# Attention's end handed over per 128 tokens, last weight pieces split inside the attention, expert planes weighed in place, 13 down products turned

## The diff under test

Signals: the end of the attention (division, turn, copy, Wo product, turn of the last norm) now signals per tile of 128 tokens, with a PSUM bank per tile. The high halves of the last three pieces of the split expert weights are written by VectorE, not ScalarE, and their place in the order moves into the attention. GpSimd takes eight early planes. Planes 4 to 6 have their gate and up products ahead of the turn of the expert weights. Every plane has a home of its own and is weighed in place, in a step `weigh` apart from `down`; the shared plane is used without a copy. Planes 0 to 12 have a down product with the weight matrix held in TensorE and the plane streamed, so the sum comes out turned; ScalarE copies it out, and a product with the identity adds it back to the four other planes. The end is added and stored per tile, by two transfers in place of one.

```diff
-FU_SLOTS = 8
-EARLY = 7
+EARLY = 8
+BY_WEIGHT = 13
+BY_VECTOR = 9
...
-    late.attn/10 late.attn/11 ... late.attn/16 late.attn/17
-    late.wo_first late.attn/18 set.split/10 set.split/11 late.wo set.spin/8 late.no_norm set.split/12 late.z_norm late.z_turn
+    set.split/10 late.attn/10 late.attn/11 late.attn/12 set.split/11 late.attn/13 late.attn/14 set.split/12
+    late.attn/15 late.attn/16 late.attn/17
+    late.wo_first late.attn/18 late.wo set.spin/8 late.no_norm late.z_norm late.z_turn
     late.route late.pick/0 late.gate_up/0 late.pick/1 late.gate_up/1 late.gate_up/2 late.gate_up/3 late.pick/2
-    late.pick/3 late.comb1_turn late.gate_up/4 late.down/0 late.gate_up/5 late.down/1 ...
-    late.gate_up/14 late.down/12 late.gate_up/15 late.down/13 late.gate_up/16 late.down/14 late.down/15 late.down/16
-    late.down/17 late.ffn_back
+    late.pick/3 late.gate_up/4 late.gate_up/5 late.gate_up/6 late.comb1_turn late.gate_up/7 late.weigh/0
+    late.gate_up/8 late.weigh/1 late.down/0 late.gate_up/9 late.weigh/2 late.down/1 ...
+    late.gate_up/16 late.weigh/9 late.down/8 late.weigh/10 late.down/9 late.weigh/11 late.down/10 late.weigh/12
+    late.down/11 late.weigh/13 late.down/12 late.weigh/14 late.weigh/15 late.turned late.down/13 late.ffn_back
...
# TensorE
             def turn_group(g):
-                pe.wait_ge(arow_ready, g + 1)
                 if g > 0:
                     pe.wait_ge(aT_ready, g)
-                for q in range(PAIRS // GROUPS):
-                    for t in range(NT):
+                for t in range(NT):
+                    pe.wait_ge(arow_ready, g * NT + t + 1)
+                    for q in range(PAIRS // GROUPS):
                         at = (g * PAIRS // GROUPS + q) * P
-                        last = nc.tensor.transpose(both(OUT_TURN, q)[:, tile(t)], arow[:, t, at:at + P], ident)
-                last.then_inc(aT_psum, 1)
+                        last = nc.tensor.transpose(out_turn(g, t, q), arow[:, t, at:at + P], ident)
+                    last.then_inc(aT_psum, 1)
             def output_product(g):
-                pe.wait_ge(aT_ready, g + 1)
                 n = PAIRS // GROUPS
                 for t in range(NT):
+                    pe.wait_ge(aT_ready, 1 + (t + 1 if g == GROUPS - 1 else 0))
                     for q in range(g * n, (g + 1) * n):
-                        last = mm(bank(0, TR)[:, tile(t)], aT[:, q, tile(t)], W("Wo", q), start=(t + q == 0),
-                                  stop=(t == NT - 1 and q == PAIRS - 1))
-                return last
+                        last = mm(WO_PS[t][:, 0:P], aT[:, q, tile(t)], W("Wo", q), start=(q == 0), stop=(q == PAIRS - 1))
+                    if g == GROUPS - 1:
+                        last.then_inc(prod_psum[LATE], 1)
...
+                elif name == "weigh":
+                    if k == 0:
+                        pe.wait_ge(combT_ready, 1)
+                    if k >= 2:
+                        pe.wait_ge(act_ready, k - 1)
+                    mm(one(WEIGHT_PS[k % 2]), sel1[:, tile(k)], comb1T[:, :], start=True, stop=True).then_inc(w1_psum, 1)
+                elif name == "down" and k < BY_WEIGHT:
+                    pe.wait_ge(act_ready, k + 1)
+                    mm(one(FFN_T), W("downT", k), fu(k), start=(k == 0), stop=(k == BY_WEIGHT - 1)).then_inc(ffn_psum, 1)
                 elif name == "down":
-                    ...
-                        for t in range(NT):
-                            last = mm(FFN_PS[:, tile(t)], fa[:, p % 3, tile(t)],
-                                      W("downT", p) if p < EP else W("sh_downT"),
-                                      start=(p + t == 0), stop=(p == PLANES - 1 and t == NT - 1))
-                        last.then_inc(ffn_psum, 1)
+                    pe.wait_ge(*gated_plane(PLANES - 1))
+                    for t in range(NT):
+                        for p in [PLANES - 1] + list(range(BY_WEIGHT, EP)):
+                            if t == 0 and p < EP:
+                                pe.wait_ge(act_ready, p + 1)
+                            mm(FFN_PS[t][:, 0:P], fu(p)[:, tile(t)], W("downT", p) if p < EP else W("sh_downT"),
+                               start=(p == PLANES - 1), stop=False)
+                        if t == 0:
+                            pe.wait_ge(yT_ready, 1)
+                        mm(FFN_PS[t][:, 0:P], yT[:, tile(t)], ident, start=False, stop=True).then_inc(ffn_rows, 1)
# ScalarE
+                elif name == "turned":
+                    act.wait_ge(ffn_psum, BY_WEIGHT)
+                    copy(yT, one(FFN_T)).then_inc(yT_ready, 1)
# VectorE
+                elif name == "split" and piece >= BY_VECTOR:
+                    dve.wait_ge(slab_in[IN_G], 16)
+                    dve.wait_ge(low_done_g, piece - FIRST_G)
+                    v.tensor_scalar(piece16(piece, 0), W(PIECES[piece][0]), WS, None, ALU.mult).then_inc(high_dve, 1)
...
                     for t in range(NT):
-                        last = v.reciprocal(den[:, g, t, :], heads_of[t][:, :, D1])
+                        if t == 0:
+                            dve.wait_ge(pv_first, g + 1)
+                        else:
+                            dve.wait_ge(pv_done, GROUP_END[g])
+                        then(v.reciprocal(den[:, g, t, :], heads_of[t][:, :, D1]))
+                        v.tensor_tensor(heads(arow[:, t, g * HG * D1:(g + 1) * HG * D1]), heads_of[t][:, :, 0:D1],
+                                        den[:, g, t, :].unsqueeze(2).broadcast_to([P, HG, D1]), ALU.mult)\
+                            .then_inc(arow_ready, 1)
...
-                        ins = v.tensor_tensor(fa[:, k % 3, :], one(WEIGHT_PS[k % 2]), fu[:, k % FU_SLOTS, :], ALU.mult)
-                    else:
-                        ins = v.tensor_copy(fa[:, k % 3, :], fu[:, k % FU_SLOTS, :])
+                    v.tensor_tensor(fu(k), one(WEIGHT_PS[k % 2]), fu(k), ALU.mult).then_inc(act_ready, 1)
                 elif name == "ffn_back":
-                    dve.wait_ge(ffn_psum, PLANES)
-                    v.tensor_tensor(Y[:, :], FFN_PS[:, 0:SH], X[:, LATE, :], ALU.add).then_inc(y_ready, 1)
+                    for t in range(NT):
+                        dve.wait_ge(ffn_rows, t + 1)
+                        v.tensor_tensor(Y[:, tile(t)], FFN_PS[t][:, 0:P], X[:, LATE, tile(t)], ALU.add)\
+                            .then_inc(y_ready, 1)
```

More of the change, by code:

```diff
@@ L125 @@
     other.v_rows late.attn/6 set.split/9 other.k_turn/0 other.k_turn/1 late.attn/7 late.attn/8 late.attn/9
-    late.attn/10 late.attn/11 late.attn/12 late.attn/13 late.attn/14 late.attn/15 late.attn/16 late.attn/17
-    late.wo_first late.attn/18 set.split/10 set.split/11 late.wo set.spin/8 late.no_norm set.split/12 late.z_norm late.z_turn
+    set.split/10 late.attn/10 late.attn/11 late.attn/12 set.split/11 late.attn/13 late.attn/14 set.split/12
+    late.attn/15 late.attn/16 late.attn/17
+    late.wo_first late.attn/18 late.wo set.spin/8 late.no_norm late.z_norm late.z_turn
     late.route late.pick/0 late.gate_up/0 late.pick/1 late.gate_up/1 late.gate_up/2 late.gate_up/3 late.pick/2
-    late.pick/3 late.comb1_turn late.gate_up/4 late.down/0 late.gate_up/5 late.down/1 late.gate_up/6 late.down/2
-    late.down/3 late.down/4 late.gate_up/7 late.down/5 late.gate_up/8 late.down/6 late.gate_up/9 late.down/7
-    late.gate_up/10 late.down/8 late.gate_up/11 late.down/9 late.gate_up/12 late.down/10 late.gate_up/13 late.down/11
-    late.gate_up/14 late.down/12 late.gate_up/15 late.down/13 late.gate_up/16 late.down/14 late.down/15 late.down/16
-    late.down/17 late.ffn_back
+    late.pick/3 late.gate_up/4 late.gate_up/5 late.gate_up/6 late.comb1_turn late.gate_up/7 late.weigh/0
+    late.gate_up/8 late.weigh/1 late.down/0 late.gate_up/9 late.weigh/2 late.down/1 late.gate_up/10 late.weigh/3
+    late.down/2 late.gate_up/11 late.weigh/4 late.down/3 late.gate_up/12 late.weigh/5 late.down/4 late.gate_up/13
+    late.weigh/6 late.down/5 late.gate_up/14 late.weigh/7 late.down/6 late.gate_up/15 late.weigh/8 late.down/7
+    late.gate_up/16 late.weigh/9 late.down/8 late.weigh/10 late.down/9 late.weigh/11 late.down/10 late.weigh/12
+    late.down/11 late.weigh/13 late.down/12 late.weigh/14 late.weigh/15 late.turned late.down/13 late.ffn_back
 """
@@ L299, in two_layer_kernel, with fu @@
         q16 = slab[IN_E][:, 0:NT * INNER].bitcast(F16).rearrange("p (t h d) -> p t h d", t=NT, d=2 * D1)
-        fu = slab[IN_E][:, 0:FU_SLOTS * SH].rearrange("p (k t) -> p k t", t=SH)
+        fu_homes = [slab[IN_E][:, :], hT[:, :, :, :].rearrange("p h j s -> p (h j s)"),
+                    kf[:, :, :].rearrange("p t i -> p (t i)")]
+        def fu(k):
+            home, slot = divmod(k, EP // 2)
+            return fu_homes[home][:, slot * SH:(slot + 1) * SH]
+        yT = qf[:, 0, 0:SH]
         vc = sb("vc", [P, H1, DV])
@@ L318, in two_layer_kernel @@
         PV = [[bank(g, RS), bank(g, TR)] for g in range(GROUPS)]
-        OUT_TURN = bank(1, SB_)
```

(103 more changed lines are left out.)

1 line of the change is left out of this document (removed).

## The computation

```python
# latents = layernorm(x) are queries and extra keys, ctx_1024 (32 rows) the other keys
attn = softmax(where(full_mask, q @ k.T * 8, -big))        # 8 heads of 64
x = x + layer_norm(concat_heads(attn @ v) @ Wo)
# grouped top-k mixture of 32 experts (I = 64) and one shared expert
xf = layernorm(x)
scores = sigmoid(xf @ gate_weight.T); sfc = scores + bias
# best 4 of 8 groups by the largest sfc, then the best 6 experts in them
tw = scores[top6] / sum * 2.5
routed = sum_e tw[e] * ((silu(xf @ gate_e.T) * (xf @ up_e.T)) @ down_e.T)
x = x + routed + (silu(xf @ sg.T) * (xf @ su.T)) @ sd.T
```

## Where the time went without the edit

| what | value |
|---|---|
| median of 3 runs | 151.86 us |
| the profiled execution's own time | 151.97 us |
| its span on the slowest core (core 3) | 150.2 us |
| spans of the eight cores | 146.9 to 150.2 us |
| busy: TensorE / VectorE / ScalarE / GpSimd | 121.7 / 87.4 / 72.9 / 63.4 us |
| one float16 product of a gate or up part, in the chain of waits at full clock | 0.11 us |
| gate times up on GpSimd, one plane (L1009, seven of them) | 725 ns |
| weighing of a plane on VectorE (L1355, sixteen) | 419 ns |
| gate times up on VectorE (L1347, ten) | 425 ns |

### One profiled run, no edit

The page is one execution under the profiler, slowest core; times in us unless marked ns, Lnnn a source line. Parts: engine busy times, 40 slices in busy tenths (PEclk is TensorE's granted clock), DMA queues, the critical chain, the costliest instruction groups (busy, mean ns, idle before and its releaser), DMA issues.

```text
span 150.2 us, 2465 instructions; the slowest of 8 cores (146.9 to 150.2 us)
## 1 busy us (share of the span) xinstructions
PE 121.7 (81%) x868; PEld 92.4 (62%) x868; DVE 87.4 (58%) x287; ACT 72.9 (49%) x148; POOL 63.4 (42%) x88
## 2 busy tenths in 40 slices
PE   6667797688787869579487999999959783999993
PEld 2243534577447759446355789899945362789982
DVE  1399778673987797948996172002024576256671
ACT  3021250824442237359694889877834084423320
POOL 8525307599577154807276009600064415310000
PEclk9999869999999999999999999999995998699999
DMA  4999999100000000000000000000000000000000
GB/s 92 253 335 303 357 297 319 77 0 2 0 1 4 0 0 2 2 0 4 0 0 0 0 4 0 0 0 4 0 0 0 0 0 0 4 2 0 2 4 35
DMA packets 2093, 7.90 MB, mean 53 GB/s; under 512 B 544, under 2 KB 1104, under 8 KB 1696
## 3 DMA queue, kind: packets, MB, share of 16 engines
q1 hardware_dynamic: 1744, 7.64, 16.0%
q10 hardware_dynamic: 336, 0.10, 0.3%
HBM read 7.61 MB, written 0.13 MB: 52 GB/s over the span
## 4 chain that ended last, share of the span: by engine, by line
PE 45%; DVE 31%; ACT 7%; issue 6%; POOL 5%; DMA 4%; SPq 1%; DVEq 0%; POOLq 0%
PE PS L635 9%; PE PS L741 5%; DVE s_nrm L1152 4%; PE PS L506 4%; DMA s_X<-x 4%; DVE s_X L1246 4%; DVE s_stat L1141 4%; PE PS L439 3%; PE PS L441 3%; PE PS L440 3%; POOL s_rstd L971 2%; PE PS L689 2%; PE PS L690 2%; DVE s_mv L1144 2%; PE PS L655 2%
## 5 line engine op out<-in xcount | busy, mean ns | idle before, releaser
L876 ACT ACTIVATE s_pr<-PS,s_shift,s_rnk 128x256 f32<-128x256 f32 x32 | 16.2, 563 | 3.6 <-PE PS L690 3.4
L452 PE MATMUL PS<-s_idle_src 128*128 128x512 f16 x55 | 16.1, 438 | 1.2 <-DVE s_idle_src L1036 1.2
L971 POOL TENSOR_TENSOR s_rstd<-s_ve,s_mhalf 128x2 f32<-128x2 f32 x14 | 10.0, 712 | 16.3 <-DVE s_ve L1147 16.0
L635 PEld LDWEIGHTS PS<-s_vt,s_pr 128*128 128x128 f32 x128 | 15.8, 191 | 1.1 <-issue 0.3
L635 PE MATMUL PS<-s_vt,s_pr 128*128 128x65 f32 x128 | 16.4, 271 | 0.1
L964 POOL TENSOR_SCALAR s_gbuf<-s_gbuf 128x512 f32<-128x512 f32 (+1 forms) x9 | 5.5, 612 | 16.3 <-ACT s_gbuf L757 15.9
L899 ACT ACTIVATE s_er<-PS 128x256 f32<-128x256 f32 x17 | 6.5, 384 | 11.3 <-PE PS L441 10.9
L986 POOL TENSOR_TENSOR s_nnk<-s_ssk,s_mhalf 128x8 f32<-128x8 f32 x4 | 6.9, 1722 | 11.9 <-DVE s_ssk L1274 11.7
L818 ACT ACTIVATE s_er<-PS,s_slab 128x256 f32<-128x256 f32 x16 | 7.4, 470 | 7.9 <-PE PS L441 7.9
L452 PEld LDWEIGHTS PS<-s_idle_src 128*128 128x128 f16 x55 | 5.9, 112 | 8.6 <-issue 4.2
L1300 DVE RECIPROCAL s_den<-PS 128x4 f32<-128x4 f32 x4 | 0.5, 168 | 18.3 <-PE PS L635 18.3
(11 more groups left out here) (235 smaller groups left out, 318.9 us busy)
## 6 DMA issues: line engine op xcount, KB each, us to landing
s_gbuf<-slab SPq DMA_DIRECT2D x1, 2176.0 KB, 18.2
s_slab<-slab SPq DMA_DIRECT2D x1, 1360.0 KB, 21.3
s_slab<-slab SPq DMA_DIRECT2D x1, 1024.0 KB, 12.4
s_slab<-slab SPq DMA_DIRECT2D x1, 768.0 KB, 8.1
s_RW<-rows SPq DMA_DIRECT2D x1, 532.0 KB, 6.3
s_slab<-slab SPq DMA_DIRECT2D x1, 516.0 KB, 9.7
s_slab<-slab SPq DMA_DIRECT2D x1, 404.0 KB, 5.3
s_X<-x SPq DMA_DIRECT2D x2, 128.0 KB, 4.2
```

What stands on the lines that cost most here:

```text
L452: mm(to, idle_src[:, 0:P], idle_src[:, :], start=True, stop=True)
L635: last = mm(PV[g][t][:, h % HG * DV:(h % HG + 1) * DV], both(pr[:, n % SLOTS, :], j)[:, tile(t)], vt[:, 2 * kp + j, h, :], start=False, st ...
L876: last = nc.scalar.activation(both(pr[:, k % SLOTS, :], j), both(SIM[SIM_BANK[k]], j), ACT.Exp, bias=shift[:, :], scale=rnk[:, hf, t, hd:h ...
L971: g.tensor_tensor(rstd[:, s, :], ve[:, s, :], mhalf[:, 0:NT], ALU.pow).then_inc(rstd_ready[s], 1)
```

## Measured

Run time went down by 2.7%.

The changed kernel took 147.71 us, median of 4 runs (146.48 to 148.81), against 151.68 us before in the same comparison: ratio 0.9731, 95% interval 0.9675 to 0.9786. That is 4.0 us or a little more, inside the predicted range (144.5 to 148.5), where 5.6 us had been forecast.

A forecast was written before the change was run, and what follows sets the result against it. Two chains were taken to bound the kernel: the attention's end, and the feed-forward stage paced by TensorE. The terms 2.0 + 0.2 + 3.3 + 0.1 = 5.6 us gave 146.2 us, range 144.5 to 148.5.

The forecast's parts named there:

- The attention's end: After the last value products: signals per 128 tokens let weighing, turns, copy and output product overlap, 2.0 us with statistics half covered.
- the turn of the last norm: Behind the attention, after the last norm: the turn handed over per tile gives 0.2 us.
- the Wo product's 1.57 us: Attention's end before: output product's eight instructions took 1.57 us, 0.94 a little earlier, so the granted clock was lower.
- the steps of one tile: Attention's end: weighing, turns and copy of the second tile about half as long each; before 0.77, 0.67 and 0.61 us.
- The feed-forward stage: TensorE sets the pace; three more planes run while VectorE picks experts; last product at 144.3 against 147.6, 3.3 us gained.
- the halved addition at its end: End of the feed-forward stage: the halved addition gives 0.1 us.
- 15.4 of products and 0.5 of waits: TensorE from first weighing, near 128.4, to last product, 144.3: planes 5.9, weighings 1.7, turned down products 5.6, others 2.2; waits 0.5.
- The turn of the expert weights: Feed-forward stage: ScalarE and GpSimd serve the three added planes at about 0.74 us each, so this turn comes 0.4 us later.
- Turned down products: Feed-forward stage: the turned form streams the same columns, so it gains next to nothing on 0.45 us.
- Splitting weights inside the attention off the path: Expert weight pieces split within the attention: claimed off the path, with no term in the sum.
- That the clock would hold: Feed-forward stage: with three planes filling TensorE's gap, the granted clock, 0.52 for 3.40 us before, should hold.
- a loss of 7.7 us: Feed-forward stage: new VectorE-TensorE waits halve the clock for half of 15.4 us, about 154 us; chance of slower 0.03.

## Looking back

### Why the prediction was right, and which terms were mis-sized

The main cause of the 4.0 us (151.68 to 147.71) is that TensorE's two pauses around the routing were shortened and filled: gate and up products of three more planes run while VectorE picks experts, and the attention's end passes on tile by tile. With the three planes alone back behind the turn of the expert weights the changed kernel took 150.19 us (ratio to before 0.987 instead of 0.973, or 2.1 us); with the attention's end alone back it took 149.79 us (0.984, or 1.6 us). By the intervals of the ratios the first is known to within about 1.4 us and the second to within about 1.0. The planes' new place does not do it by itself: made alone in the kernel before, that move left the time not told apart from before (ratio 0.996, 0.991 to 1.001). It pays only together with the rest of the new stage, and which part of the rest it needs, no run shows.

- **The direction and the two places were right.** On core 0, whose clock stayed full there in both kernels, the stretch from the last value products to the sigmoid fell from 11.67 to 9.99 us. From the sigmoid to the last addition the same core fell from 25.60 to 24.36 us; there it had lost clock before (0.93) and not after, and a fall at that place costs 0.43 us in the changed kernel (core 6, 24.79 us).
- **The attention's end was forecast at 2.0 us, and 0.2 for the turn of the last norm, together 2.2; it gave 2.07 against core 3, from which the forecast was read, and 1.68 against core 0.** That the size came out is partly luck, for two steps of the working failed. The forecast put the Wo product's 1.57 us down to the lower clock, as its eight instructions had taken 0.94 us a little earlier. In fact the clock was full for the first 0.58 us and at 0.51 for the last 0.99; and at full clock, following a wait, the eight took 1.17 us (core 0 before) and 1.20 in the changed kernel. And the steps of one tile were to take half as long as those of two: two transposes took 0.41 to 0.44 us where four took 0.67. On the other side 0.19 us of the gain is not the handover but the third weight piece, which the forecast put at nothing: with the weight pieces alone put back, the stretch from the Wo product to the sigmoid took 6.72 instead of 6.53 us.
- **The feed-forward stage was forecast at 3.3 us, and 0.1 for the halved addition at its end; together they gave 2.49 against core 3 and 1.24 against core 0.** The forecast read one core, the slowest, whose clock fell right behind the pause; on five of the eight cores it had fallen as the pause began, where TensorE had little to do. The term that was too small lies behind the first weighing of a plane. That came 7.1 us after the sigmoid, 7.2 forecast; but from there to the last product 16.9 us passed, and 15.9 had been forecast, 15.4 of products and 0.5 of waits. After the last gate product alone 4.33 us passed for 3.25 us of products, so 1.1 us of waits, since weighings and down products there go back and forth between VectorE and TensorE. The addition took 0.29 instead of 0.42 us, and from it to the end of the span, with two transfers in place of one, passed 1.97 instead of 2.13 us.
- **The turn of the expert weights was forecast 0.4 us later because ScalarE and GpSimd serve more planes ahead of it. The size was right by luck, the path was another.** It came 6.03 us after the sigmoid instead of 5.64 on core 3; TensorE waited for VectorE's last step, and that step was held up beside GpSimd (next section but one).
- **Turned down products worth next to nothing: right.** Without them the stretch was 24.03 us instead of 24.36, and the time 146.92 us, which the runs do not tell apart from 147.71.
- **Splitting weights inside the attention off the path: wrong for the changed kernel.** Put back, the stretch to the end of the Wo product took 4.10 us instead of 3.46, and the clock fell between 117 and 121 us on six of eight cores; the kernel took 148.5 us, which by its interval is not told apart from 147.71. Before, ScalarE's second split ended at 111.75 us on core 3, 0.2 ahead of the copy's turn; once the copy is due earlier, the split stands in front of it. Of the 1.18 us which that stretch gained on core 0, 0.64 need the move.
- **That the clock would hold: right in the profiled execution on seven of eight cores.** Before, the clock fell on every core between 111 and 121 us, and on three cores a second time at 125 to 127 us. In the changed kernel's profile it fell there on one core of eight; with the attention's end put back, on seven. The waits between VectorE and TensorE, by which the forecast feared a loss of 7.7 us, did not bring it down: it stood at 1.00 through the three stretches on those seven. In the other three executions the slowest core lost more clock (0.965 and 0.977, where the profiled one had 0.988), and no trace shows where. On the profiled executions' slowest cores the three stretches gained 4.54 us; what the others lost, so that the medians lie only 4.0 apart, stays open. The Trainium skill, page "TensorE: Matmul & The Clock Gate", section "HAM oscillation — how this bites in real kernels", says that a TensorE left waiting drops to the lower clock and meets its next work slow; the trace of core 3 before agrees, where TensorE waited 2.4 us for the picks, the clock fell as the wait ended, and the next 3.40 us ran at 0.52. It does not follow each time: with the three planes back behind the turn all eight cores had that wait, and the clock fell behind it on two.

### What to carry to other kernels

Before sizing a stage, read it on several cores, and note where the clock fell: a fall cost 0.43 us where it came as the picks began and TensorE had little to do (24.79 against 24.36 us), and 1.23 us where it came behind the pause (27.36 against 26.13, with the three planes back). A change that removes the pause is worth different amounts to the two. Falls ahead of the changed part shift whole spans by 1 to 2 us, so compare stretches and not spans. When a hand-over is made faster, look at what else stands in the order of the engines that it passes: work that ended 0.2 us ahead of its turn before becomes the new wait. Filling a pause with independent products paid 1.8 to 3.0 us of the stage in the changed kernel, and nothing sure in the kernel before, where three down steps in a row waited behind it; products left over without such company at the end of the stage paid 1.1 us for the trip between two engines.

### What the runs showed of the hardware that had not been expected

VectorE is held up beside GpSimd, by fits and starts. The same subtraction (128 x 64, the last step before the turn of the expert weights) took 0.22 us before on core 3, when GpSimd's products had just ended, and 0.63 us after, with GpSimd busy through it. From the timeline of core 3 before and core 0 after:

```profile
126.56 0.22 DVE L1058 TENSOR_TENSOR s_part<-s_comb,s_part 128x64 f16<-128x64 f32 x1
...
123.25 2.96 POOL L1009 TENSOR_TENSOR s_slab<-s_er,s_fu_copy 128x256 f32<-128x256 f32 x4 [3.38 <-ACT s_fu_copy L757]
```

```profile
121.39 0.63 DVE L1095 TENSOR_TENSOR s_part<-s_comb,s_part 128x64 f16<-128x64 f32 x1
...
118.08 4.55 POOL L1046 TENSOR_TENSOR s_slab<-s_er,s_fu_copy 128x256 f32<-128x256 f32 x6 [4.43 <-ACT s_fu_copy L782]
```

So the 0.4 us by which the picks became longer than on core 3 is VectorE's, and it falls on the chain. The Trainium skill, page "GPSIMD Engine Reference", section "1. Specifications", says that GpSimd shares its SBUF interfaces with VectorE and that VectorE instructions in a 2-port performance mode or with two SBUF inputs meet contention; this subtraction has two, and the trace agrees with 0.63 against 0.22 us.

It is not an even slowdown. Over all profiled cores of all seven kernels, the subtraction and the cast ahead of it took 0.22 to 0.23 and 0.20 us on the 11 cores where GpSimd was idle during both; on the other 45, one or both of them took 0.60 to 0.77 us, and where only one did, the other kept its usual time. The cast has a single input and was held up as well, on five cores before (0.61 to 0.77 us), so the time from the sigmoid to the turn varied there already. In the same way the last norm's two instructions took 0.78 us with a piece's low half on GpSimd beside them and 0.60 without, which is the 0.19 us between the Wo product and the sigmoid when the weight pieces were put back.
